# Two arms of a branch exchanged on three engines, and a second expert tile computed ahead of the router's weights

### Which function is being tuned?

```python
# token mixer, T = 8 steps of a recurrence in both directions, then a projection
up = relu(a + shift_r(up) @ W2.T + b2)        # the same for down with shift_l
h = relu(c + shift_r(up) @ W4.T + b4 + shift_l(down) @ W4.T + b4)
# gated linear attention of the normalized h, with a running maximum of gates
h = h + attn(layernorm(h))
# experts
xf = layernorm(h)
w = softmax(mean(xf, axis=0) @ Wr + br)       # (256 tokens, 8): one set of weights for all images
h1 = relu(bn(einsum('bfd,edh->bfeh', xf, W1) + b1))
h2 = relu(bn(einsum('bfeh,ehk->bfek', h1, W2) + b2))
out = h + einsum('bfed,fe->bfd', einsum('bfeh,ehd->bfed', h2, Wo) + bo, w)
```

### What does the change do?

On TensorE, ScalarE and VectorE the test is turned round: the expert stage is now a function `experts()`, called in the arm `wide == 0`, which comes first; the other arm holds the plain pass with a copy of the expert stage behind it. GpSimd and SyncE keep the branch as it was. `N_PARKED` goes from 1 to 2, so the tables of stored and made tiles have ten and 54 entries, and in the router's section one `l1`, `l2`, `h1` and `park` more are computed. (`plain_turns` is the body of the old arm.)

```diff
+        def load_wide(engine):
+
+            engine.wait_ge(wide_ready, 1)
+            return engine.value_load(wide_i[:, :], min_val=0, max_val=1)
+
         def plain_pass(engine, turn, prepare=None, again=None):
 
-            engine.wait_ge(wide_ready, 1)
-            wide = engine.value_load(wide_i[:, :], min_val=0, max_val=1)
+            wide = load_wide(engine)
             with engine.If(wide != 0):
...
+                plain_turns(engine, turn, prepare, again)
...
-        N_AHEAD, N_PARKED, ON_DVE = 8, 1, 6
+        N_AHEAD, N_PARKED, ON_DVE = 8, 2, 6
...
-            plain_pass(act, turn, again=ahead_again)
...
+            def experts():
+
+                h1(0)
+                act.wait_ge(b["nmx"], 1)
+                nc.scalar.activation(wx, wx, ACT.Exp).then_inc(b["ex"], 1)
+
+                park(0)
+                h1(1)
+                park(1)
+                h1(2)
+                act.wait_ge(b["w_mm"], 1)
+                nc.scalar.activation(WM_BY_PAIR[:, 2:4], QBALL[:, 1024:2048].rearrange("p (j v c) -> p j v c", j=2, v=2),
+                                     ACT.Identity).then_inc(b["ws_out"], 1)
...
+            wide = load_wide(act)
+            with act.If(wide == 0):
+                experts()
+            with act.Else():
+                plain_turns(act, turn, again=ahead_again)
+                experts()
...
-            l1(0)
-            pe.wait_ge(s["feat_out"], SB * (G - 1))
-            pe.wait_ge(wide_ready, 1)
...
+            def experts():
+
+                l1(0)
+                pe.wait_ge(s["feat_out"], SB * (G - 1))
...
+                l2(0)
+                l1(1)
+
+                pe.wait_ge(b["wn"], 1)
                 for t in range(2):
...
+                mm.then_inc(b["wt_mm"], 1)
+                l2(1)
+                l1(2)
+                pe.wait_ge(b["wt_out"], 1)
+                pe.wait_ge(pick_ready, 5)
...
+                mm.then_inc(b["w_mm"], 1)
+
+                l2(2)
+                l1(3)
+                bias_out()
...
+            wide = load_wide(pe)
+            with pe.If(wide == 0):
+                experts()
+            with pe.Else():
+                plain_turns(pe, turn, wait_cleared, ahead_step)
+                experts()
...
+            wide = load_wide(dve)
+            with dve.If(wide == 0):
+                experts()
+            with dve.Else():
+                plain_turns(dve, turn, again=ahead_again)
+                experts()
```

More of the change, by code:

```diff
@@ L298, in settle, with plain_turns @@
                 engine.wait_ge(s["hr_out"], 2 * it - 2)
+        def plain_turns(engine, turn, prepare=None, again=None):
+            if prepare:
+                prepare()
+            for g in range(G):
+                turn(g + G, True, False, False, True)
+                turn(g + (G + 1), False, True, False, True)
+                turn(g + (G + 2), False, False, True, True)
+            engine.wait_ge(s["rs2_out"], 4 * G)
+            engine.wait_ge(s["xn2_out"], 4 * G - 4)
+            engine.wait_ge(s["feat_out"], 2 * SB * (G - 1))
+            if again:
+                for i in range(N_AHEAD + 1):
+                    again(i, N_AHEAD)
+        def load_wide(engine):
+            engine.wait_ge(wide_ready, 1)
+            return engine.value_load(wide_i[:, :], min_val=0, max_val=1)
         def plain_pass(engine, turn, prepare=None, again=None):
-            engine.wait_ge(wide_ready, 1)
-            wide = engine.value_load(wide_i[:, :], min_val=0, max_val=1)
+            wide = load_wide(engine)
             with engine.If(wide != 0):
[L305 to L316, removed]
-        N_AHEAD, N_PARKED, ON_DVE = 8, 1, 6
+                plain_turns(engine, turn, prepare, again)
+        N_AHEAD, N_PARKED, ON_DVE = 8, 2, 6
         stored = [EP * i for i in range(N_AHEAD + N_PARKED)]
@@ L790, in park @@
                                          bias=t2_pos[:, k, p:p + 1]).then_inc(b["parked"], 1)
[L793 to L809, removed]
+            def experts():
[9 more added lines that the diff above has]
+                                     ACT.Identity).then_inc(b["ws_out"], 1)
+                for i in range(N_PARKED + 1, len(made)):
+                    h1(i)
+                    F, p = made[i - 2] // EP, made[i - 2] % EP
+                    if i > N_PARKED + 1 and p == EP - 1:
+                        act.wait_ge(b["l3_mm"], F + 1)
+                        after(act, b["res_sum"], F - 1)
+                        nc.scalar.activation(RQ[F % 2], QB[1][:, :], ACT.Identity).then_inc(b["res_q"], 1)
+            wide = load_wide(act)
[4 more added lines that the diff above has]
+                experts()
         @block.tensor
@@ L1174, in wait_cleared @@
                 pe.wait_ge(feat_cleared, 5)
-            plain_pass(pe, turn, wait_cleared, ahead_step)
             def bias_out():
@@ L1220, in l3 @@
                     mm.then_inc(b["l3_mm"], 1)
-            l1(0)
-            pe.wait_ge(s["feat_out"], SB * (G - 1))
-            pe.wait_ge(wide_ready, 1)
[L1225 to L1230, removed]
-                for t in range(2):
[L1232 to L1263, removed]
+            def experts():
+                l1(0)
+                pe.wait_ge(s["feat_out"], SB * (G - 1))
+                pe.wait_ge(s["den_sq"], 2 * G)
+                for t in range(2):
+                    pe.matmul(QB[t][:, 0:E], ones_row[:, :], br_row[:, :], start=True, stop=False)
+                    pe.matmul(QB[t][:, 0:E], feat[:, P * t:P * t + P], wr[:, :], start=False, stop=False)
+                for n in range(SB):
+                    pe.wait_ge(b["xn2_last"], n // 2 + 1)
+                    for t in range(2):
+                        o = (G - 1) * PC + T * n + P * t
+                        mm = pe.matmul(QB[t][:, 0:E], XN2[:, o:o + P], wr[:, :], start=False, stop=(n == SB - 1))
+                        if n == SB - 1:
+                            mm.then_inc(b["lg_mm"], 1)
+                l2(0)
+                l1(1)
+                pe.wait_ge(b["wn"], 1)
+                for t in range(2):
+                    mm = pe.transpose(QB[3][:, P * t:P * t + P], wn[:, t, :, :].rearrange("p j r -> p (j r)"), ident[:, :])
+                mm.then_inc(b["wt_mm"], 1)
[3 more added lines that the diff above has]
+                pe.wait_ge(pick_ready, 5)
+                for v in range(2):
+                    for j in range(EP):
+                        mm = pe.matmul(QB[j][:, T * v:T * v + T], pick[32 * j:32 * j + E, D * v:D * v + P], wt[32 * j:32 * j + E, :],
+                                       start=True, stop=True)
+                mm.then_inc(b["w_mm"], 1)
+                l2(2)
+                l1(3)
+                bias_out()
+                n = len(made)
+                for i in range(N_PARKED + 2, n + 2):
+                    if i < n:
+                        l1(i)
+                    if i - 1 < n:
+                        l2(i - 1)
+                    t = made[i - 2]
+                    if t - 1 in stored_in:
+                        l3(t - 1)
+                    l3(t)
@@ L1623, in _ @@
             turn(G + 1, False, False, True)
[L1624 to L1647, removed]
             def weigh(t):
@@ L1680, in token_major @@
                 nc.vector.transpose(OUTT[F % 2], RES[F % 2]).then_inc(b["tr_out"], 1)
[L1682 to L1693, removed]
@@ L1694, in _, with experts @@
-            finish(2 * G - 1)
-            token_major(2 * G - 1)
+            def experts():
+                for h in range(2):
+                    dve.wait_ge(s["rs2_out"], 2 * G - 1 + h)
+                    nc.vector.tensor_tensor(xn2(G - 1, h), hh(G - 1, h), RSL[:, hs(h)], ALU.mult).then_inc(b["xn2_last"], 1)
+                dve.wait_ge(b["wn_cleared"], 1)
+                lg = QBALL[:, 0:1024].rearrange("p (t c) -> p t c", t=2)[:, :, 0:E]
+                dve.wait_ge(b["lg_mm"], 2)
+                nc.vector.tensor_reduce(wmx, lg, AX_X, ALU.max).then_inc(b["mx"], 1)
+                dve.wait_ge(b["mx"], 1)
+                nc.vector.tensor_tensor(wx, lg, wmx.unsqueeze(2).to_broadcast([P, 2, E]), ALU.subtract).then_inc(b["nmx"], 1)
+                dve.wait_ge(b["ex"], 1)
+                nc.vector.tensor_reduce(wsm, wx, AX_X, ALU.add).then_inc(b["sm"], 1)
+                dve.wait_ge(b["sm"], 1)
+                nc.vector.reciprocal(wrc, wsm).then_inc(b["rc"], 1)
+                dve.wait_ge(b["rc"], 1)
+                nc.vector.tensor_tensor(wn[:, :, :, 0:E], wx.unsqueeze(2).to_broadcast([P, 2, EP, E]),
+                                        wrc.unsqueeze(2).unsqueeze(3).to_broadcast([P, 2, EP, E]), ALU.mult).then_inc(b["wn"], 1)
+                dve.wait_ge(b["wt_mm"], 1)
+                nc.vector.tensor_copy(wt, QB[3][:, 0:T]).then_inc(b["wt_out"], 1)
+                dve.wait_ge(b["w_mm"], 1)
+                nc.vector.tensor_copy(WM_BY_PAIR[:, 0:2], QBALL[:, 0:1024].rearrange("p (j v c) -> p j v c", j=2, v=2))                .then_inc(b["w_out"], 1)
```

(15 more changed lines are left out.)

### What did one profiled run look like?

One profiled execution on the slowest core, in us unless ns is written; L12 is line 12 of the kernel. 1 busy time (PEld: TensorE's weight loads), 2 busy tenths in 40 slices (PEclk: granted clock), 3 DMA queues, 4 the chain that ended last, 5 costly groups with the idle time before them and its releaser, 6 DMA issues.

```text
span 558.8 us, 11816 instructions
## 1 busy us (share of the span) xinstructions
PE 527.7 (94%) x4698; PEld 239.5 (43%) x4698; DVE 402.9 (72%) x699; ACT 378.3 (68%) x671; POOL 142.7 (26%) x156
## 2 busy tenths in 40 slices
PE   6999999999999999999999998787999999999994
PEld 5534454444454454454454443333533333333331
DVE  6338989948948948948948936962388888666664
ACT  1668879769769769869869869775345445555551
POOL 9400201331141141241241241140032232313110
PEclk8999999999999999999999999997799999999998
DMA  3340000000000000000000000000002122121122
GB/s 69 90 98 2 1 22 1 2 22 2 1 22 1 2 22 2 1 23 2 1 3 0 1 2 1 0 2 6 1 1 39 21 39 37 22 39 20 23 36 39
DMA packets 41147, 10.05 MB, mean 18 GB/s; under 512 B 39670, under 2 KB 39838, under 8 KB 41086
## 3 DMA queue, kind: packets, MB, share of 16 engines
q1 hardware_dynamic: 39941, 8.32, 8.2%
q0 software_dynamic: 768, 0.69, 0.5%
q10 hardware_dynamic: 376, 0.21, 0.1%
HBM read 4.62 MB, written 4.59 MB: 16 GB/s over the span
## 4 chain that ended last, share of the span: by engine, by line
PE 72%; DVE 16%; ACT 5%; issue 5%; DMA 1%; ACTq 0%; DVEq 0%
PE TB L849 12%; PE QB L1217 10%; PE TB L983 10%; PE TB L991 5%; PE QB L991 4%; PE QB L884 4%; PE QB L904 4%; PE TB L963 3%; PE TB L831 3%; PE QB L928 3%; PE QB L911 2%; PE TB L911 2%; DVE U L1317 2%; ACT LF_UT L671 2%; DVE AT L1336 2%
## 5 line engine op out<-in xcount | busy, mean ns | idle before, releaser
L849 PE MATMUL TB<-U,w2T 64*64 64x512 f32 x896 | 144.6, 604 | 0.3 <-ACT U L551 0.3
L551 ACT ACTIVATE U<-TB 128x512 f32<-128x512 f32 x176 | 96.7, 596 | 40.9 <-PE TB L831 40.5
L782 ACT ACTIVATE E<-TB,bn_t 128x512 f32<-128x512 f32 x112 | 70.9, 684 | 67.8 <-PE TB L983 67.8
L831 PE MATMUL TB<-X,w_in 42*64 42x512 bf16 x512 | 75.1, 386 | 3.8 <-DMA X<-x_parts_by_row 2.3
L983 PE MATMUL TB<-XN,fw 64*64 64x512 f32 x512 | 71.0, 605 | 4.0 <-issue 3.7
L849 PEld LDWEIGHTS TB<-U,w2T 64*64 64x64 f32 x896 | 49.4, 135 | 38.2 <-issue 17.5
L884 PE MATMUL QB<-XC_IS,wproj 64*64 64x512 f32 x384 | 61.6, 604 | 3.2 <-ACT LI L680 2.7
L1317 DVE TENSOR_SCALAR U<-TB 128x512 f32<-128x512 f32 x80 | 52.5, 685 | 15.4 <-PE TB L831 15.3
L1217 PE MATMUL QB<-E,fwo 64*64 64x512 f32 x224 | 58.0, 590 | 0.8 <-DVE E L1662 0.8
L1217 PE MATMUL QB<-E,fwo_sw 64*64 64x512 f32 x224 | 57.3, 590 | 0.0
L1662 DVE SCALAR_TENSOR_TENSOR E<-QB,t_neg,AT 128x512 f32<-128x512 f32 x54 | 38.1, 746 | 21.8 <-PE QB L991 21.8
(11 more groups left out here) (252 smaller groups left out, 949.1 us busy)
## 6 DMA issues: line engine op xcount, KB each, us to landing
result<-V SPq DMA_DIRECT2D x64, 64.0 KB, 1.8
X<-x_parts_by_row SPq DMA_DIRECT2D x45, 48.0 KB
XN<-in_ffn_v SPq DMA_DIRECT2D x2, 256.0 KB, 4.6
XN<-in_ffn_g SPq DMA_DIRECT2D x2, 256.0 KB, 5.8
x_parts_by_row<-XN SPq DMA_DIRECT2D x3, 112.0 KB, 2.7
fw<-in_ffn_W POOLq DMA_DIRECT2D x2, 128.0 KB, 3.3
XN<-in_x SPq DMA_DIRECT2D x1, 224.0 KB, 2.9
X<-x_parts_by_row ACTq DMA_DIRECT2D x3, 48.0 KB
```

The source lines that it names most:

```text
L551: nc.scalar.activation(U3[:, 2 * j:2 * j + 2, 1:T + 1], rowsof(TB[j][:, :]), ACT.Relu)\
L782: nc.scalar.activation(H1[i % 2][:, k, :], TB[k][:, :], ACT.Relu, bias=bn_t[:, 0, p:p + 1]).then_inc(b["h1"], 1)
L831: mm = pe.matmul(TB[j][half[out_half], :], w_in[D * r:D * r + KA, 0, :], XB[D * r:D * r + KA, buf, 512 * j:512 * j + 512], start=(k == 0), ...
L849: pe.matmul(TB[j][half[r ^ (j in SWAPPED[k, late])], :], w2T[half[r], D * r:D * r + D], U3[half[r], 2 * j:2 * j + 2, 2 * down:2 * down + T ...
```

### What were the times without the change?

| | us |
|---|---|
| median of 3 runs | 560.83 |
| profiled execution, its time | 560.58 |
| profiled execution, its span | 558.8 |
| TensorE busy | 527.7 (94%) |
| VectorE busy | 402.9 (72%) |
| ScalarE busy | 378.3 (68%) |
| chain that ended last: share of TensorE | 72% |

### Faster or slower?

Run time went down by 0.69%.

The changed kernel takes 557.72 us (median of 5 runs, 557.58 to 557.84) against 560.83 us (median of 5 runs, 559.25 to 561.67). The ratio on record is 0.9931, 95% interval 0.9907 to 0.9954; the two medians differ by 3.1 us.

A forecast was written before the change was run, and what follows sets the result against it. The prediction took TensorE to bound the kernel at the change. Its terms, -2.3 us for the jump, +1.4 for the second tile and -0.5 for the clock, sum to -1.4 us: 559.4 us, range 557.2 to 561.4.

The forecast's parts named there:

- a shorter gap: Between the pipeline's last pass and the experts: removing TensorE's jump, not the flag load, saves 2.3 of 3.67 us idle.
- the clock: In the router's section: a shorter gap may hold TensorE's clock at full speed a little longer, worth 0.5 us.
- the second tile: Moves 1.7 us of loop matmuls into the router's section, which has hardly any idle time to fill: loss of 1.4 us.
- The jump behind the experts costs nothing: At the kernel's end: the moved jump comes after VectorE's last piece, under the last store, so it adds no time.

### Why was the forecast wrong in size and right in direction?

The forecast was 559.4 us, 1.4 us faster, from three terms: 2.3 us for a shorter gap, 0.5 us for the clock, and 1.4 us lost by the second tile. 3.1 us were measured. The mechanism in front of the experts was right, and its size was off: the gap was worth 3.7 us and not 2.3, which is what made the gain larger than forecast; the end of the kernel, put at nothing, cost 1.5 us; and the clock may have given more than 0.5 us.

**The main cause is TensorE's jump over the long arm in front of the experts.** With the arms exchanged on TensorE alone the kernel took 557.42 us, ratio 0.9938; with all exchanged but TensorE it took 562.14 us, ratio 1.0018, no faster than before (560.29 us beside both). The gap between TensorE's last product before the branch and its first behind it was 3.67 us, and is none now.

**The gap was the jump, not the load of the flag.** The forecast took 2.3 of the 3.67 us for the jump and left 1.4 us for loading and testing the flag, with nothing but a guess to split them. With the flag still loaded and tested, and no jump, the gap measures nothing: the first product behind the branch starts at 384.70 us and the last one before it ends at 384.74 us. The trace before had what was needed. The branch instruction of TensorE took 3.80 us there and takes 0.09 us where it doesn't jump; the load takes 0.49 us in both and is hidden under the last products. Beside it, four packets of code moved from 383 to 388 us, where the changed kernel moves none from 381 to 388 us (with TensorE alone jumping there are two, in a queue that is empty there when only the other two engines jump). The stall goes with the fetch of code at the jump's target. The Trainium skill, "Runtime: NRT & Kernel Launch", section "Instruction fetch mechanics", says that a taken branch to code outside what has been prefetched waits for a fetch of the target; this case's traces agree, with 3.2 to 3.7 us of idle time in each of the three profiles in which TensorE jumps (3.67 before, 3.23 with all arms put back, 3.27 with TensorE alone put back). The Trainium skill's page "Advanced Engine Details and Errata", section "Control Flow Timing", gives about 0.11 us for a compare and branch; TensorE's, where it doesn't jump, took 0.09 us here, and where it does 3.3 to 3.8 us.

**The clock may have been worth more than 0.5 us, but that isn't shown.** In the two profiles compared, l1(0) and the logits went from 6.75 to 4.07 us, 2.68 us less, at a granted clock of 0.56 and then 1.00. The profile after lost 0.88 us ahead of the branch, where the same code ran and its clock was 0.57 from 361 to 369 us against 1.00; together 1.8 us for these two executions. The logits' 16 products took 3.56 us in all three profiles with TensorE's gap, and 1.93, 1.93, 2.54, 2.82 and 2.89 us in the five without it, so they do run faster without the gap. But the whole stretch up to the loop does not follow: with one tile parked and no gap, TensorE ran at the half level from 386 to 401 us. Over all runs the granted clock averages 0.9792 in the five runs of the kernel after and 0.977 in 21 of before; at a span of 559 us, 2 x (1 - clock) x span gives 23 and 26 us at the half level, about 2.5 us less (this counts the end of the kernel too, where TensorE has no product left). Two runs of the kernel before itself tell the price: 559.29 us at 0.982 and 562.99 us at 0.975, 3.7 us for 8 us at the half level. So the clock readings give about 1.2 us, an estimate from these pairs. Whether that came from the missing gap stays open: with all arms put back, gap included, ten runs averaged 0.9799, higher than the kernel after, and took 561.19 us. The Trainium skill's page "TensorE: Matmul & The Clock Gate", section "What's actually happening", says that how many of a kernel's first matmuls run at the lower clock varies between runs of the same kernel. This case's traces show such a variation, though not in the first 5 us, where the granted clock is 1.00 in all eight profiles: from 5 to 20 us it was 0.77 in three, 0.89 in one and 1.00 in four, over the same code.

**The second tile brought no gain, as forecast.** The forecast had it lose 1.4 us, for want of waits to fill. It takes 1.72 us out of the loop, but from the second hidden layer of the first parked tile to the loop TensorE needs 13.04 instead of 10.24 us, 1.08 us more than the tile's own 1.72 us: it now waits 1.00 and 0.58 us for ScalarE, where it waited 0.30 us before. With the arms as they were and the tile kept, the same sum gives 0.77 us (12.73 us for the section). In the timed runs this is hard to see: without the tile the exchanged kernel took 557.54 us, with it 557.72 us, at the same mean clock (0.9793 and 0.9792). With the tile and the old arms it took 561.19 us, ratio 0.9998 (0.9975 to 1.002), but at a mean clock of 0.9799 against 0.977, which by the price above would have made it some 1.5 us faster, an estimate. Whether the tile costs 0 or 1 us stays open.

**"The jump behind the experts costs nothing" was wrong.** It was argued that the jump moved behind the experts lies under the last store. From VectorE's last transpose to the end it was 3.98 us and is 5.51 us. With no arm on the three engines, so no jump on any of them, it is 4.0 us, and the kernel takes 555.55 us (0.9896, interval 0.9861 to 0.9931). VectorE's own jump isn't needed for it: with the arms put back on VectorE alone the end is 5.4 us. TensorE's jump suffices (with the arms exchanged on it alone: 5.4 us), and without it the other two still make it 5.0 us. The jump's engine has nothing more to do, but its code is fetched while the last stores go out: one issue of SyncE takes 1.2 to 1.7 us instead of 0.36 us when TensorE jumps, and the last four stores of the kernel after land after a median of 2.7 instead of 1.8 us. That the fetch is what holds up the issue is inferred from the two falling together in all four profiles with TensorE's jump; why it should was not tried.

The terms as measured on the two profiles: gap -3.7, clock -1.8 (2.68 less 0.88), tile +1.1, end +1.5 us, together -2.9 us, the difference of the spans. The forecast's too small gap and clock and its missing end cancelled each other in part, so it came nearer to the measured time than its terms deserve; that is luck.

### What carries over to other kernels?

Put the arm that is always taken directly behind the test, on the engine that is the bottleneck at that point; a jump over a long arm stops it for 3 to 4 us here. On the engines with slack the exchange brought nothing that can be measured: 557.42 us with TensorE alone exchanged, 557.72 us with all three. When an idle stretch is put down to "issue", ask for the branch instruction by its line: its duration splits the jump from the load of the flag, and packets in the instruction queues at that time tell of a code fetch. A jump moved to the end of a kernel is not free if stores are still going out: it cost 1.5 of the 3.7 us here. And compare the granted clocks of two profiles before their spans.

### What did the runs show of the hardware that was not expected?

A load of a flag into a register (0.49 us, under products still running) and a branch that isn't taken (0.09 us) left no gap on TensorE, though the same place with a taken jump stood still for 3.7 us. The code fetch of one engine was seen beside a held-up DMA issue on another (1.7 us instead of 0.36 us) at the end of the kernel. And the time of the kernel before spreads by 3.9 us in 21 runs, 559.11 us at a granted clock of 0.982 and 562.98 us at 0.975, more than the whole gain of this change, while the five runs taken of the changed kernel lay within 0.3 us of each other and ten runs of its nearest relative, with one tile parked, within 5.8 us (554.24 to 560.0): medians of few runs can hide this.
